# Attention sweep of a graph attention layer: chosen mask columns as the stationary operand, 132 value columns streamed, two heads a pass

### What does this kernel compute?

```python
h = (x_tan @ W.T).reshape(n, H, D)                       # n = 8192, H = 4, D = 32
e_l = jnp.einsum('nhd,hd->nh', h, a_l)
e_r = jnp.einsum('nhd,hd->nh', h, a_r)
logits = leaky_relu(e_l[:, None, :] + e_r[None, :, :], negative_slope=0.2)
logits = jnp.where((adj + eye > 0)[:, :, None], logits, NEG_INF)
attn = softmax(logits, axis=1)
out = silu(jnp.einsum('ijh,jhd->ihd', attn, h).reshape(n, -1) + bias)
```

### What does the change do?

- The chosen mask of 128 neighbours by 128 rows becomes the stationary operand, and 132 fp16 columns stream past it: for both branches the high and low part of 32 values and the weight. The result has rows i on the partitions already.
- Only the lower branch is chosen by an AND. The sum of the upper branch is the sum over the whole mask, from a matmul of its own, less the sum over the lower branch of the upper branch's values. The XOR goes.
- A step is two tiles of two heads (four tile-heads as before, 512 steps as before). The whole mask serves two heads in one matmul of 2 x 66 columns. So a step has 8 x 2 x 3 = 48 matmuls of a 128x128 stationary operand with 132 columns.
- PSUM holds 8 banks with 396 columns, one for each 128 rows; at the end of a run ACT copies them out one by one, and PE begins the next run bank by bank behind it. The turning matmuls go. DVE puts the branches together in four pieces.
- The values stay in SBUF. Their store to DRAM and 512 loads go. 33 masks instead of 64 are made before the sweep, 479 in it.
- DVE works out 772 of the 2048 sides instead of 372, ACT 1276 instead of 1676.

```diff
-ST = 4
+ST = 2
+HP = 2
+PAIRS = H // HP
+MASKS_BEFORE = 33
+MASK_RING = MASKS_BEFORE + 35
...
+        vals = k.sb("vals", [P, NT, H, 2, 2, DV], FP16)
+        mask = k.sb("mask", [P, MASK_RING, WB], U8)
...
 def sides_on_vector(k, last_window):
-    return (ST - 1,) if last_window or k in VECTOR_STEPS else ()
-VECTOR_STEPS = (0, 2, 3, 5, 6, 8, 9, 11, 12, 13, 15)
+    both = last_window or k in BOTH_STEPS
+    return tuple(hh * ST + ST - 1 for hh in range(HP)) if both else ((HP - 1) * ST + ST - 1,)
+BOTH_STEPS = (1, 3, 5, 7, 10, 12, 14, 17, 19, 21, 23, 26, 28, 30)
+TAKE_AT = 2
+SUM_AT = (5, 6, 7, 8)
...
             def _(act):
+                def take_sums(run):
+                    if run > 0:
+                        act.wait_ge(summed, run)
+                    if run >= PAIRS and run % PAIRS == 0:
+                        act.wait_ge(reduced, run // PAIRS)
+                    for t in range(WT):
+                        act.wait_ge(block_done, run * WT + t + 1)
+                        nc.scalar.activation(sums[:, t, :], ps[:, t, 0:COLS], ACT.Copy).then_inc(taken, 1)
...
             def _(dve):
                     if step >= SEL_RING:
-                        dve.wait_ge(step_done, step - SEL_RING + 1)
-                    rows = mask_of(w * NT + k * ST, ST).bitcast(UINT32)
-                    chosen = sel32[:, step % SEL_RING]
-                    nc.vector.tensor_tensor(chosen[:, 1], side32[:, step % SIDE_RING], rows,
-                                            ALU.bitwise_and).then_inc(sel1_ready, 1)
+                        wait_summed(dve, step - SEL_RING)
+                    rows = masks.place(mask, T, ST).rearrange("p t i -> p (t i)").bitcast(UINT32)
+                    nc.vector.tensor_tensor(sel32[:, step % SEL_RING], side32[:, step % SIDE_RING],
+                                            rows.unsqueeze(1).to_broadcast([P, HP, ST * WB // 4]),
+                                            ALU.bitwise_and).then_inc(sel_ready, 1)
...
-                    dve.wait_ge(sel1_ready, step + 1)
-                    nc.vector.tensor_tensor(chosen[:, 0], chosen[:, 1], rows, ALU.bitwise_xor).then_inc(sel0_ready, 1)
...
             def _(pe):
+                for run, w, pair, k, step in steps():
+                    pe.wait_ge(sel_ready, step + 1)
+                    for b in range(WT):
+                        if k == 0 and run > 0:
+                            pe.wait_ge(taken, (run - 1) * WT + b + 1)
+                        cols = slice(b * P, (b + 1) * P)
+                        for i in range(ST):
+                            t = k * ST + i
+                            for hh in range(HP):
+                                nc.tensor.matmul(ps[:, b, hh * HC:(hh + 1) * HC], sel[:, step % SEL_RING, hh, i, cols].bitcast(F8),
+                                                 vals[:, t, pair * HP + hh, :, :, :].rearrange("p g s d -> p (g s d)"),
+                                                 start=(k == 0 and i == 0 and hh == 0), stop=(t == NT - 1),
+                                                 skip_group_check=True)
+                            op = nc.tensor.matmul(ps[:, b, HP * HC:COLS].rearrange("p (h x) -> p h x", h=HP),
+                                                  masks.place(mask, w * NT + t).squeeze(1)[:, cols].bitcast(F8),
+                                                  vals[:, t, pair * HP:(pair + 1) * HP, 1, :, :].rearrange("p h s d -> p h (s d)"),
+                                                  start=False, stop=(t == NT - 1), skip_group_check=True)
+                        if k == STEPS - 1:
+                            op.then_inc(block_done, 1)
+                    if k < STEPS - 1:
+                        op.then_inc(step_done, 1)
```

More of the change, by code:

```diff
@@ L83, in row_statistics @@
     link(nc.vector.tensor_tensor(var, var, tmp, ALU.add))
-PARTS_RING = 4
 class Masks:
@@ L102, in __init__, with place @@
         self.diagonals = 0
+    @staticmethod
+    def place(mask, T, tiles=1):
+        return mask[:, T % MASK_RING:T % MASK_RING + tiles, :]
     def load(self, sp, T):
@@ L213, in attention_layer @@
             lo_ready = s.sem("lo_ready")
-            parts_out = [s.sem(f"parts_out{u}") for u in range(PARTS_RING)]
-            MASKS_AT_PROJECTION = 3
+            MASKS_AT_PROJECTION = 1
             MASKS_AT_FACTORS = 3
@@ L237, in _ @@
                         sp.dma_start(a_blk[rows, H + h:H + h + 1], a_r[h, :].unsqueeze(1)).then_inc(w_in, 16)
-                    for T in range(NT + ADJ_RING - 1):
+                    for T in range(MASKS_BEFORE + ADJ_RING - 1):
                         masks.load(sp, T)
@@ L249, in _ @@
                     link(nc.gpsimd.memset(ones[:, :], 1.0))
[L251 to L263, removed]
                 @block.scalar
@@ L351, in _ @@
                     for at in range(MASKS_AT_FACTORS):
-                        masks.make(dve, at, mask0[:, at, :], ident[:, :])
+                        masks.make(dve, at, masks.place(mask, at).squeeze(1), ident[:, :])
                     dve.wait_ge(rooted, 1)
@@ L537, in attention_sweep @@
+def attention_sweep(nc, N, masks, mask, vals, bias, left_t, att_d, square, right, scale01, ident):
     NT = N // P
     NW = N // WB
-    HALF = WB // 2
     STEPS = NT // ST
-    RUNS = NW * H
+    RUNS = NW * PAIRS
     TOTAL = RUNS * STEPS
-    DEN_ROWS = 32 * 3 + 2
+    HC = 4 * DV
+    COLS = HP * HC + HP * 2 * DV
     with ExitStack() as ctx:
         s = Scope(nc, ctx, "att")
[L547 to L551, removed]
-        neg_right = s.sb("neg_right", [P, STEPS, H])
[L553 to L557, removed]
+        left = s.sb("left", [P, 2, HP, WB])
+        side = s.sb("side", [P, SIDE_RING, HP, ST, WB], I8)
+        sel = s.sb("sel", [P, SEL_RING, HP, ST, WB], U8)
+        neg_right = s.sb("neg_right", [P, STEPS, H])
+        sums = s.sb("sums", [P, WT, COLS])
+        rec = s.sb("rec", [P, WT, HP])
@@ L602, in load_left @@
                     if run >= 2:
[L604 to L615, removed]
+                        sp.wait_ge(sel_ready, (run - 1) * STEPS)
+                    pair, w = run % PAIRS, run // PAIRS
+                    rows = left_t[pair * HP:(pair + 1) * HP, w * WB:(w + 1) * WB]
+                    sp.dma_start(left[:, run % 2, :, :], rows.partition_broadcast(P)).then_inc(left_in[run % 2], 16)
                 def store_rows(w):
@@ L623, in _ @@
                 load_left(0)
-                load_values(0)
-                for run, w, h, k, step in steps():
+                for run, w, pair, k, step in steps():
                     if k == 0 and run + 1 < RUNS:
                         load_left(run + 1)
-                    T = NT + step + ADJ_RING - 1
+                    T = MASKS_BEFORE + step + ADJ_RING - 1
                     if T < masks.total:
                         masks.load(sp, T)
-                    if step + 1 < TOTAL:
-                        load_values(step + 1)
-                    if w > 0 and h == 1 and k == STEPS - 1:
+                    if w > 0 and pair == 0 and k == STEPS - 1:
                         store_rows(w - 1)
@@ L639, in _ @@
             def _(act):
-                def copy_values(run):
-                    act.wait_ge(step_done, (run + 1) * STEPS)
-                    act.wait_ge(fold_ps, run * WT)
-                    for a in range(2):
-                        nc.scalar.activation(acc_v[:, a, :], ps_v[:, run % 2, a, :], ACT.Copy).then_inc(copied_v, 1)
+                def take_sums(run):
[6 more added lines that the diff above has]
+                        nc.scalar.activation(sums[:, t, :], ps[:, t, 0:COLS], ACT.Copy).then_inc(taken, 1)
@@ L655, in _ @@
-                for run, w, h, k, step in steps():
+                    nc.scalar.activation(tanh, att[:, :, :], ACT.Square, scale=0.5).then_inc(squared, 1)
+                for run, w, pair, k, step in steps():
                     if step >= SIDE_RING:
-                        act.wait_ge(sel1_ready, step - SIDE_RING + 1)
+                        act.wait_ge(sel_ready, step - SIDE_RING + 1)
                     if k == 0:
                         act.wait_ge(left_in[run % 2], 16 * (run // 2 + 1))
-                    for j in range(ST):
+                    for j in range(HP * ST):
@@ L662, in _ @@
                         if j not in sides_on_vector(k, w == NW - 1):
-                            t = k * ST + j
-                            op = nc.scalar.activation(side[:, step % SIDE_RING, j, :], left[:, run % 2, :], ACT.Sign,
-                                                      bias=right[:, t, h:h + 1])
+                            hh, t = j // ST, k * ST + j % ST
+                            h = pair * HP + hh
+                            op = nc.scalar.activation(side[:, step % SIDE_RING, hh, j % ST, :], left[:, run % 2, hh, :],
+                                                      ACT.Sign, bias=right[:, t, h:h + 1])
@@ L666, in _ @@
                     op.then_inc(side_act, 1)
```

(103 more changed lines are left out.)

175 lines of the change are left out of this document (44 added, 131 removed).

### What did one profiled run look like?

The page is one execution under the profiler, slowest core; times in us unless marked ns, Lnnn a source line. Parts: engine busy times, 40 slices in busy tenths (PEclk is TensorE's granted clock), DMA queues, the critical chain, the costliest instruction groups (busy, mean ns, idle before and its releaser), DMA issues. The chain is left out here.

```text
span 2857.4 us, 53402 instructions; the slowest of 8 cores (2833.8 to 2857.4 us)
## 1 busy us (share of the span) xinstructions
PE 2412.7 (84%) x21039; PEld 1277.2 (45%) x21039; DVE 2565.0 (90%) x3773; ACT 2219.6 (78%) x2950; POOL 323.6 (11%) x357
## 2 busy tenths in 40 slices
PE   3708998899889888898889989999468999987999
PEld 2503444344334444444434434444255666663465
DVE  5679999999999999999999999999578999987265
ACT  1139999999999999999999999999355666663111
POOL 0000000000000000000000000000035777760000
PEclk9759999999999999999999999999758999998987
DMA  6876666666566666666666666321310000008700
GB/s 196 265 231 187 200 200 198 184 200 201 174 209 200 191 192 201 194 196 189 203 191 193 197 194 200 100 62 44 97 49 1 1 1 1 1 1 281 248 4 4
DMA packets 196996, 420.20 MB, mean 147 GB/s; under 512 B 19957, under 2 KB 103925, under 8 KB 196490
## 3 DMA queue, kind: packets, MB, share of 16 engines
q1 hardware_dynamic: 183930, 403.32, 45.9%
q10 hardware_dynamic: 12816, 13.45, 1.5%
HBM read 403.46 MB, written 13.24 MB: 146 GB/s over the span
## 5 line engine op out<-in xcount | busy, mean ns | idle before, releaser
L664 ACT ACTIVATE att_side<-att_left,gat_right 128x1024 int8<-128x1024 f32 x1676 | 1747.8, 1145 | 13.6 <-DMA att_left<-left_t 11.9
L802 PE MATMUL att_ps_v<-att_sel,att_vals 128*64 128x512 fp8e4 x8192 | 1008.9, 390 | 240.7 <-DVE att_sel L767 231.1
L802 PEld LDWEIGHTS att_ps_v<-att_sel,att_vals 128*64 128x64 f16 x8192 | 473.8, 111 | 656.6 <-issue 369.2
L815 PE MATMUL att_ps_d<-att_sel,gat_wden 128*2 128x512 fp8e4 x8192 | 533.6, 381 | 17.6 <-DVE att_sel L767 17.6
L755 DVE TENSOR_TENSOR att_sel<-att_side,gat_mask 128x1024 uint32<-128x1024 uint32 x304 | 372.3, 1225 | 5.6 <-ACT att_side L664 2.5
L767 DVE TENSOR_TENSOR att_sel<-att_sel,gat_mask 128x1024 uint32<-128x1024 uint32 x304 | 372.4, 1225 | 0.0
L815 PEld LDWEIGHTS att_ps_d<-att_sel,gat_wden 128*2 128x2 f16 x8192 | 149.5, 81 | 361.7 <-issue 241.0
L738 DVE TENSOR_SCALAR att_side<-att_left,att_neg_right 128x1024 uint8<-128x1024 f32 x372 | 280.2, 753 | 6.5 <-DMA att_left<-left_t 6.5
L755 DVE TENSOR_TENSOR att_sel<-att_side,att_mask 128x1024 uint32<-128x1024 uint32 x208 | 254.5, 1224 | 0.4 <-issue 0.4
L767 DVE TENSOR_TENSOR att_sel<-att_sel,att_mask 128x1024 uint32<-128x1024 uint32 x208 | 254.7, 1224 | 0.0
L120 DVE TENSOR_SCALAR gat_mask<-gat_adjr 128x1024 uint8<-128x1024 f32 x304 | 210.6, 693 | 37.4 <-DMA gat_adjr<-in_adj_w_dram 35.9
(11 more groups left out here) (299 smaller groups left out, 2942.1 us busy)
## 6 DMA issues: line engine op xcount, KB each, us to landing
gat_adjr<-in_adj_w_dram SPq DMA_DIRECT2D x512, 512.0 KB, 4.0
att_vals<-values_d SPq DMA_DIRECT2D x512, 128.0 KB, 3.8
gnn_adjr<-in_adj_own_dram SPq DMA_DIRECT2D x16, 2048.0 KB, 16.0
att_left<-left_t SPq DMA_DIRECT2D x32, 512.0 KB, 5.0
values_d<-prep_parts ACTq DMA_DIRECT2D x16, 512.0 KB, 3.0
att_d<-att_att SPq DMA_DIRECT2D x8, 512.0 KB, 5.7
gnn_w<-in_w_t_dram SPq DMA_DIRECT2D x2, 1364.0 KB
gnn_w<-in_w_t_dram SPq DMA_DIRECT2D x2, 512.0 KB
```

The source lines that it names most:

```text
L664: op = nc.scalar.activation(side[:, step % SIDE_RING, j, :], left[:, run % 2, :], ACT.Sign, bias=right[:, t, h:h + 1])
L802: op = nc.tensor.matmul(ps_v[rows, run % 2, a, :], vals[:, step % VALUE_RING, j, g, :], streamed(step, g, j, a), start=(k == 0 and j == 0) ...
L815: op = nc.tensor.matmul(ps_d[row:row + 2, a, :], wden[:, k * ST + pair + odd, h, g, :], streamed(step, g, pair + odd, a), start=(k == 0 an ...
```

### What were the times without the change?

| what | before |
|---|---|
| time, median of 3 (lowest to highest) | 2845.67 us (2841.76 to 2865.58) |
| profiled execution: span of its slowest core | 2857.4 us |
| spans of its 8 cores | 2833.8 to 2857.4 us |
| busy over the span | DVE 2565.0 (90%), PE 2412.7 (84%), ACT 2219.6 (78%), PEld 1277.2 (45%) |
| 800 to 1200 us, inside the sweep, busy of 400 us | DVE 399.35, ACT 396.97, PE 357.77, PEld 166.02 |
| granted clock and transfers there | 0.98; 197 GB/s, 64% of the DMA engines |
| window of the sweep | about 210 to 2040 us |
| idle of DVE in front of the first 304 masks, ended by the adjacency's transfer | 35.9 us |
| DVE on one 128x264 f32 sum in the sweep | 435 ns |
| ACT on one 128x512 f32 copy out of PSUM | 591 ns |

### What did the forecast say?

The prediction took DVE to bound the sweep before and PE after: 1,526 us plus run ends and jitter, about 1,575 instead of 1,828. Sum: 2846 - 253 - 15 + 5 = 2,583 us, range 2,510 to 2,710.

### What happened to the run time?

Run time went down by 7.4%.

| what | before | after |
|---|---|---|
| time, median (lowest to highest) | 2855.62 us (2841.76 to 2879.04) | 2640.78 us (2632.69 to 2645.09) |
| ratio | 1 | 0.9259, 95% interval 0.9217 to 0.9301 |
| span of the slowest core | 2857.4 us | 2642.5 us |
| first AND of the sweep starts | 212.5 us | 168.4 us |
| first AND to last AND | 1809.1 us | 1638.6 us |

The kernel is 7.4% faster. Some executions run longer with one die at a lower granted clock; the ratios and their intervals leave these out, while medians and ranges hold every execution, so a ratio is not exactly the quotient of two medians.

A forecast was written before the change was run, and what follows sets the result against it.

The forecast's parts named there:

- The XOR goes, 1.13 us a step: DVE in the sweep: the change removes the XOR of 1.13 us, leaving AND, masks and sides at 2.70 us a step.
- A wide load hides almost wholly behind 128 columns: PE's weight loads in the sweep: nearly hidden behind the matmuls, so a pair of load and matmul takes 62 ns.
- So PE decides: Sweep: DVE and ACT lie close under PE's need, so PE sets the pace with 48 pairs, 2.98 us a step.
- VectorE's step, 2.93 us, a sweep of 1,500 us: DVE in the sweep: 2.70 us a step plus 0.23 for putting sums together and rows' ends, 2.93 us or 1,500 us.
- ScalarE's 1,400 us: ACT in the sweep: 1276 sides of 1.04 us and 128 copies of about 0.5, some 1,400 us, 2.75 a step.
- Run ends 2 us each and 20 us of jitter: Sweep: fifteen run ends where PE follows ACT's copies cost about 2 us each; jitter between three engines some 20 us.
- 15 us ahead of the sweep: Before the sweep: 31 masks and the store of values go where DVE partly waits for the adjacency, saving 15 us.
- The 5 us for a longer tail: After the sweep: the longer tail of the last run gives back about 5 us.
- the bound of 1,575: Whole sweep: PE's 1,526 us with run ends and jitter takes about 1,575 us instead of 1,828.
- The way to the other side: PE's fp8 loads don't hide: 80 ns a pair, sweep 1,966 us, kernel about 2,970; slower by over 1% given 0.07.

### Why was the prediction right in its outcome and wrong about the bound?

The forecast was 2,583 us with a range of 2,510 to 2,710; measured were 2,640.78 us, ratio 0.9259. The main cause of the gain is that VectorE, which bounds the attention sweep before and after, has less to do in a step: the XOR is gone, and only part of the time is taken up by more sides. With the XOR put back on VectorE and its old share of sides, and everything else of the change left in, the kernel took 2,871.75 us, 1.0081 of the kernel before.

The moved sides belong to the cause. Before, ScalarE was busy 397 us of 400 as well: 1,748 us with its 1,676 sides and some 51 with copies and row work, in a sweep of 1,809. With the XOR gone and no side moved, ScalarE alone would have kept the sweep near 1,800 us (an estimate; no run has this kernel). So the gain is the XOR's time on VectorE, shared out between two full engines by the 400 sides that went from ScalarE to VectorE. The run with the XOR put back restores both loads and doesn't tell them apart.

- **The XOR goes, 1.13 us a step, while masks and sides take some back.** Right, and it carries the gain. An estimate from start-to-start times: 512 XORs are 579 us; 400 more sides at 0.67 take back 268, 31 more masks 19, and the two costs that the sum didn't have, told below, 56 and 75. That leaves 161 of the 170.5 us by which the sweep got shorter.
- **"A wide load hides almost wholly behind 128 columns", 62 ns for a pair of weight load and matmul.** Right in kind, a little high: the pace is 58 ns at 2.4 GHz and 110 ns at 1.2 GHz, with a 128x128 fp8 load in each pair. The f32 matmuls of the kernel before, halved to one pass, had given 61. By the Trainium skill, page "TensorE: Matmul & The Clock Gate", section "Back-to-back issue gap", the gap of isolated matmuls is N/2.4 + 2.5 ns, an estimate of 57.5 ns for 132 columns; the pairs of this trace come out at that, 58. The same section gives about 81 ns for load and matmul pairs of 128 columns; here pairs of 132 columns ran at 58, and the measurement decides. At the 81 ns of the Trainium skill 48 pairs would take 3.89 us, an estimate, more than the 3.5 us of a whole step of the kernel before.
- **"So PE decides": TensorE sets the pace, at 2.98 us a step.** This step failed. 48 pairs of 58 ns are 2.78 us, and VectorE needs more. With a third of TensorE's pairs left out the time stayed, 2,631.97 against 2,640.78 us.
- **VectorE's step, 2.93 us, a sweep of 1,500 us.** Mis-sized, and it was the term that counted: the sweep, from its first to its last AND, took 1,639 us. The sum used start-to-start times from the old order, in which another operation stood behind a side. In the new order the AND follows at once and waits for that side's end: 0.78 us instead of 0.67, some 56 us in 512 steps. With the mask put between them the kernel took 2,598.47 us, a ratio of 0.9099 instead of 0.9259, some 46 us less. ScalarE's 1,400 us were about right: 1,355 in sides and 68 in copies and row work.
- **No term for transfers.** This was the largest omission. The row terms of two heads come in one load of 1 MB at the start of a run; three slots for adjacency tiles, at 3.1 us a step, don't outlast it, and VectorE stood still once a run, 75 us in all on the slowest core. With that load cut into four parts spread over the run the kernel took 2,580.46 us, a ratio of 0.9021 instead of 0.9259, some 68 us less. The Trainium skill, page "DMA: Bandwidth & Descriptors", section "Two DMAs through the same engine are not ordered", has it that descriptors of one queue of a DMA engine start in order; the adjacency tiles that came late behind the 1 MB load (12.4 to 14.5 us to land, where the median is 3.8) fit that. The kernel before had half the load, twice as often, at a slower pace, and waited 0.7 us for adjacency tiles in the sweep of its slowest core, at most 2.1 on any.
- **Run ends 2 us each and 20 us of jitter.** Not seen on VectorE, which waited 0.8 us for TensorE in the sweep. TensorE itself waited 7.1 us for ScalarE's copies in 12 waits, about half a microsecond each. Its low clock behind its gaps shows in no wait of VectorE beyond these 0.8 us.
- **15 us ahead of the sweep.** Too small: the first AND came 44 us earlier. VectorE waited 35.2 us for adjacency tiles in that stage before and 2.1 us after; with 31 masks fewer to make, almost the whole wait goes as well as their work, some 19 us, while its waits for TensorE there grew from 10 to 19 us. No run took this part by itself. The 5 us for a longer tail didn't show: 835.8 us from the last AND to the end before, 835.6 after.

That the time fell into the range is thus in part luck. Errors of opposite sign met: about 139 us of VectorE's time were missed against 1,500, of which the bound of 1,575 that was put on TensorE instead hid 75; the sweep before was taken as 1,828 us where it is 1,809; and ahead of the sweep 29 us too little were gained. With 58 ns a pair and VectorE's own 1,500 us the same sum would have given 2,508 us, below the stated range. With the load in four parts and the mask between side and AND, the sweep took 1,522 us, close to the 1,500 that VectorE's operations alone had been given.

The way to the other side (80 ns a pair, 2,970 us, break-even near 75 ns) left out the 50 us of run ends and jitter that the main sum has; with them break-even is near 73 ns. The measured 58 ns is far from either.

### What carries over to other kernels?

When an operation goes from a saturated engine, write down the new order of that engine and ask of each neighbour pair whether the second waits for the first's end: the mean start-to-start time of the old order holds only for independent neighbours. When two loads become one of twice the size on a queue that also feeds the bounding engine, compare its landing time with the ring's slack at the new, faster pace; spreading it in four parts gave some 68 us here. When two engines are nearly full, an operation taken from one helps only as far as work can be moved between them. And check a "who decides" claim with the engine's own waits: an engine at 90% busy that idles only for its neighbour is carried along.

### What did the runs show of the hardware?

- Pairs of a full 128x128 fp8 weight load and a matmul of 132 fp16 columns ran at 58 ns each at the high clock and 110 ns at the low one: the load is hidden nearly wholly at either level, although each load is recorded with 96 to 99 ns.
- After VectorE stood still around 990 us, TensorE ran at half clock from 996 to 1003 us (0.51 granted). In 800 to 1200 us the granted clock averaged 0.97; in the kernel with a third of the pairs left out it was 0.93, and with the load in four parts and the mask between side and AND, where TensorE was busy 383 us of 400, it was 0.99.
- On VectorE a mask-AND that waits for the end of the 128x1024 f32 side ahead of it began 0.78 us after that side's start; an operation that waits for nothing of the sort began 0.66 to 0.67 us after it.
- A 1 MB load, one row block broadcast to all partitions, took 8.6 to 15.0 us to land beside the other traffic of the sweep, 11.1 in the median; the quarter loads took 4.2 to 11.9 us, 6.6 in the median, and the half-size loads of the kernel before 3.6 to 8.4, 4.9 in the median.
